# Second cross attention of a two-layer decoder: the copy of the turned queries moves from ScalarE to VectorE, 26 layer norms from VectorE to GpSimd, a factor of a quarter from queries to keys, and maxima are written negated

### What does this kernel compute?

```python
def _fq_sym(x, axis):
    s = jnp.max(jnp.abs(x), axis=axis, keepdims=True) / 127.0
    s = jnp.maximum(s, 1e-08)
    q = jnp.clip(jnp.round(x / s), -127.0, 127.0) * s
    return x + jax.lax.stop_gradient(q - x)

def _fq_unsigned(x, axis):
    s = jnp.max(x, axis=axis, keepdims=True) / 255.0
    s = jnp.maximum(s, 1e-08)
    q = jnp.clip(jnp.round(x / s), 0.0, 255.0) * s
    return x + jax.lax.stop_gradient(q - x)
...
q = (x @ Wq + bq).reshape(1, B * N, H, hd)          # 2048 rows, 16 heads of 16
kv = (cond @ Wkv + bkv).reshape(1, -1, 2, H, hd)    # 512 rows
k, v = (kv[:, :, 0], kv[:, :, 1])
scale = 1.0 / np.sqrt(hd).astype(np.float32)        # a quarter
q = jnp.transpose(q * scale, (0, 2, 1, 3))
...
q = _fq_sym(q, axis=-1)
k = _fq_sym(k, axis=-1)
v = _fq_sym(v, axis=2)
attn = jnp.einsum('bhqd,bhkd->bhqk', q, k)
attn = jax.nn.softmax(attn.astype(jnp.float32), axis=-1)
attn = _fq_unsigned(attn, axis=-1)
out = jnp.einsum('bhqk,bhkd->bhqd', attn, v)
...
return out @ Wp + bp
```

### What was edited?

The copy of the turned queries from PSUM (16 of 128x1024 bf16) is done by VectorE (`dve_q3T`, round 13) and no longer by ScalarE (`act_q3T`). The normalisations of tiles 4 to 15 of s = 4 and of tiles 0 to 13 of s = 5 are done by GpSimd (`pool_norm1`) in the same rounds. The scale of the queries is kept once (`sq`), in the place of a quarter of it and its negative (`sq`, `nsq`, `s4`); the quarter is multiplied into the scales of the keys. The row maxima are written negated, so that the bias takes the positive scale. A name function `xn_of` says which signal a normalisation gives; the hunks left out replace `at("xn", s, t)` by `at(*xn_of(s, t))`.

```diff
--- before.py
+++ after.py
@@ -234,6 +234,10 @@
         def normed(s, t):
             return xall[0 if s == 2 else 1][:, t, :] if s in (2, 5) else xn[:, t % 2, :]
 
+        def xn_of(s, t):
+
+            return ("xn_p" if s == 4 and t > 3 or s == 5 and t < T - 2 else "xn"), s, t
+
         ln_before = {}
 
         def ln_stat(q, s, t):
@@ -255,7 +259,15 @@
                 q.wait_ge(at("ln_t", *before) if before else None)
             q.wait_ge(at("rstd", s, t), at("ve", s, t), *base)
             q.e.tensor_scalar(normed(s, t), x[:, t, :], mv[:, t, 0:1], rstd[:, t:t + 1],
-                              ALU.subtract, ALU.mult).then_inc(*up("xn", s, t))
+                              ALU.subtract, ALU.mult).then_inc(*up(*xn_of(s, t)))
+
+        def pool_norm1(q, s, t, base=()):
+
+            if s not in (2, 5):
+                before = ln_before.get((s, t // 2))
+                q.wait_ge(at("ln_t", *before) if before else None)
+            q.wait_ge(at("rstd", s, t), *base)
+            q.e.tensor_scalar(normed(s, t), x[:, t, :], mv[:, t, 0:1], rstd[:, t:t + 1], ALU.subtract, ALU.mult).then_inc(*up(*xn_of(s, t)))
 
         def ln_stats(q, s, p):
             for t in (2 * p, 2 * p + 1):
@@ -276,7 +288,7 @@
             b, free = banks.take(ring, ("ln", s, p), [("xnT", s, p)])
             q.wait_ge(at("consts", "all"), *free)
             for j in (0, 1):
-                q.wait_ge(at("xn", s, 2 * p + j))
+                q.wait_ge(at(*xn_of(s, 2 * p + j)))
                 for k in (0, 1):
                     mm = q.e.transpose(PS[b][:, 256 * k + 128 * j:256 * k + 128 * j + 128],
                                        normed(s, 2 * p + j)[:, 128 * k:128 * k + 128], idf[:, :])
...
@@ -1483,8 +1495,11 @@
                 e.tensor_scalar(kv_s, kv_am, 1.0 / 127.0, 1e-8, ALU.mult, ALU.max).then_inc(*q.step())
                 yield
                 q.wait_ge(q.chain())
-                e.reciprocal(kv_r, kv_s).then_inc(*up("kv_r", c))
-                for _ in range(9):
+                e.reciprocal(kv_r, kv_s).then_inc(*q.step())
+                yield
+                q.wait_ge(q.chain())
+                e.tensor_scalar(kv_s, kv_s, 0.25, None, ALU.mult).then_inc(*up("kv_r", c))
+                for _ in range(8):
                     yield
                 for o in range(2):
                     q.wait_ge(at("kv_k", c), at("kM0"))
@@ -1565,8 +1580,8 @@
                 self.am, self.qf = wk(16), wk(256)
                 self.Q3 = wk(512, BF).rearrange("p (h c) -> p h c", c=64)
                 self.q3T = [wk(512, BF).rearrange("p (g n) -> p g n", g=8) for _ in range(2)]
-                self.sq, self.nsq = [wk(16) for _ in range(2)], [wk(16) for _ in range(2)]
-                self.rq, self.s4, self.mm, self.nb = wk(16), wk(16), wk(16), wk(16)
+                self.sq = [wk(16) for _ in range(2)]
+                self.rq, self.mm, self.nb = wk(16), wk(16), wk(16)
                 self.se, self.rs = [wk(16) for _ in range(2)], wk(16)
                 self.ee = [wk(1024) for _ in range(3)]
                 self.ei = [wk(512, BF) for _ in range(2)]
@@ -1671,7 +1686,7 @@
 
             def dve_queries(self, q, t):
 
-                e, qf, am, s4, rq = q.e, self.qf, self.am, self.s4, self.rq
+                e, qf, am, sq, rq = q.e, self.qf, self.am, self.sq[t % 2], self.rq
                 q3 = heads(qf, 16)
                 q.wait_ge(at("c1_q", t), *ends(4), at("c1_Q3", t - 1))
                 e.tensor_tensor(qf, PS[banks.of["c1_q", t]][:, 0:256], bq1, ALU.add).then_inc(*up("c1_qf", t))
@@ -1679,13 +1694,11 @@
                 q.wait_ge(at("c1_qf", t), at("kv_Vq"))
                 e.tensor_reduce(am, q3, AX, ALU.max, apply_absolute_value=True).then_inc(*q.step())
                 yield
-                q.wait_ge(q.chain())
-                e.tensor_scalar(s4, am, 1.0 / 127.0, 4e-8, ALU.mult, ALU.max).then_inc(*q.step())
-                yield
                 q.wait_ge(q.chain(), at("c1_exp", t - 2, H - 1))
-                e.tensor_scalar(self.sq[t % 2], s4, 0.25, None, ALU.mult).then_inc(*q.step())
-                e.tensor_scalar(self.nsq[t % 2], s4, -0.25, None, ALU.mult).then_inc(*up("c1_sq", t))
-                e.reciprocal(rq, s4).then_inc(*q.step())
+                e.tensor_scalar(sq, am, 1.0 / 127.0, 4e-8, ALU.mult, ALU.max).then_inc(*up("c1_sq", t))
+                yield
+                q.wait_ge(at("c1_sq", t))
+                e.reciprocal(rq, sq).then_inc(*q.step())
                 yield
                 q.wait_ge(q.chain())
                 e.tensor_tensor(q3, q3, bc(rq, 2, 16), ALU.mult).then_inc(*q.step())
@@ -1695,12 +1708,16 @@
 
             def dve_max(self, q, t, h):
                 q.wait_ge(at("c1_s", t, h), at("c1_nb", t - 1, h), *ends(4))
-                q.e.tensor_reduce(self.mm[:, h:h + 1], PS[banks.of["c1_s", t, h]][:, :], AX, ALU.max).then_inc(*up("c1_mx", t, h))
+                q.e.tensor_reduce(self.mm[:, h:h + 1], PS[banks.of["c1_s", t, h]][:, :], AX, ALU.max, negate=True).then_inc(*up("c1_mx", t, h))
 
             def dve_round(self, q, n):
 
                 q.wait_ge(at("c1_exp", *self.unit(2 * n + 1)), at("c1_at", n - 2))
                 q.e.tensor_scalar(self.ei[n % 2], self.ee[n % 3], MAGIC, MAGIC, ALU.add, ALU.subtract).then_inc(*up("c1_ei", n))
+
+            def dve_q3T(self, q, t):
+                q.wait_ge(at("c1_qt", t), at("c1_s", t - 2, H - 1), *ends(4))
+                q.e.tensor_copy(self.q3T[t % 2], PB[banks.of["c1_qt", t]].rearrange("p (g n) -> p g n", g=8)).then_inc(*up("c1_q3", t))
 
             def dve_on(self, q, t):
                 q.wait_ge(at("c1_rs", t), at("c1_pv", 8 * t + 7), at("c1_ot", t - 1))
@@ -1716,6 +1733,7 @@
                 experts[1].dve_rank_init(q)
                 queries, rank = [self.dve_queries(q, 0)], []
                 steps(queries, 99)
+                self.dve_q3T(q, 0)
                 for i, (t, h) in enumerate(self.rounds):
                     if 1 <= i < self.N + 1:
                         self.dve_max(q, *self.unit(i - 1))
@@ -1732,17 +1750,15 @@
                         e.reciprocal(self.rs, self.se[(t - 1) % 2]).then_inc(*up("c1_rs", t - 1))
                     if h == 10 and 1 <= t < T + 1:
                         self.dve_on(q, t - 1)
+                    if h == 13 and t + 1 < T:
+                        self.dve_q3T(q, t + 1)
                     if h == 14 and 1 <= t < T + 1:
                         q.wait_ge(at("c1_ot", t - 1), at("c1_o", t - 2))
                         e.tensor_copy(self.OnT, halves(PS[banks.of["c1_ot", t - 1]][:, 0:256])).then_inc(*up("c1_OnT", t - 1))
                     if h in (10, 11) and self.ln4(t):
                         ln_stat(q, 4, 2 * self.ln4(t) + h - 10)
-                    if h in (14, 15) and self.ln4(t):
-                        ln_norm1(q, 4, 2 * self.ln4(t) + h - 14)
                     if h in (5, 6) and self.ln5(t) is not None:
                         ln_stat(q, 5, 2 * self.ln5(t) + h - 5)
-                    if h in (7, 8) and self.ln5(t) is not None:
-                        ln_norm1(q, 5, 2 * self.ln5(t) + h - 7, ends(4))
                     if h == 1 and self.ln5(t - 1) is not None:
                         rank.append(experts[1].dve_rank_a(q, self.ln5(t - 1)))
                     if h == 9 and self.ln5(t - 1) is not None:
@@ -1750,10 +1766,6 @@
                     steps(rank)
 
 
-            def act_q3T(self, q, t):
-                q.wait_ge(at("c1_qt", t), at("c1_s", t - 2, H - 1), *ends(4))
-                q.e.copy(self.q3T[t % 2], PB[banks.of["c1_qt", t]].rearrange("p (g n) -> p g n", g=8)).then_inc(*up("c1_q3", t))
-
             def act_exp(self, q, t, h):
                 n = H * t + h
                 q.wait_ge(at("c1_nb", t, h), at("c1_ei", n // 2 - 3), at("c1_rs", t - 2))
@@ -1765,7 +1777,6 @@
                 q.e.copy(self.aT[n % 3], PB[banks.of["c1_at", n]]).then_inc(*up("c1_aT", n))
 
             def scalar(self, q):
-                self.act_q3T(q, 0)
                 for i, (t, h) in enumerate(self.rounds):
                     if 8 <= i < self.N + 8 and i % 2 == 0:
                         self.act_turn(q, i // 2 - 4)
@@ -1777,8 +1788,6 @@
                         ln_copy(q, 4, self.ln4(t - 1))
                     if h == 12 and self.ln5(t) is not None:
                         ln_copy(q, 5, self.ln5(t))
-                    if h == 13 and t + 1 < T:
-                        self.act_q3T(q, t + 1)
 
 
             def pool_Q3(self, q, t):
@@ -1788,7 +1797,7 @@
 
             def pool_nb(self, q, t, h):
                 q.wait_ge(at("c1_mx", t, h), at("c1_sq", t), at("c1_exp", t - 1, h))
-                q.e.tensor_scalar(self.nb[:, h:h + 1], self.mm[:, h:h + 1], self.nsq[t % 2][:, h:h + 1], LN255, ALU.mult, ALU.add).then_inc(
+                q.e.tensor_scalar(self.nb[:, h:h + 1], self.mm[:, h:h + 1], self.sq[t % 2][:, h:h + 1], LN255, ALU.mult, ALU.add).then_inc(
                     *up("c1_nb", t, h))
 
```

(28 more changed lines are left out.)

### What does the profiler show before the change?

The page is one execution under the profiler, slowest core; times in us unless marked ns, Lnnn a source line. Parts: engine busy times, 40 slices in busy tenths (PEclk is TensorE's granted clock), DMA queues, the critical chain, the costliest instruction groups (busy, mean ns, idle before and its releaser), DMA issues.

```text
span 1482.3 us, 25491 instructions
## 1 busy us (share of the span) xinstructions
PE 1209.2 (82%) x8255; PEld 840.4 (57%) x8255; DVE 870.5 (59%) x2380; ACT 674.2 (45%) x1412; POOL 440.5 (30%) x682
## 2 busy tenths in 40 slices
PE   4789998993899999567888778777887848999992
PEld 3467666772466666335666445555555535877651
DVE  3646664674123222257686598999999842644454
ACT  2245444231211111114445499999999932333210
POOL 1000101345400000232332144565666541000276
PEclk8799999996899999759899878988878758999997
DMA  7765752212111111354352200000000013445343
GB/s 147 165 137 125 157 122 98 89 43 79 46 47 44 47 47 39 101 123 113 83 147 48 78 39 1 16 23 23 30 30 29 23 41 109 150 152 155 111 133 119
DMA packets 83197, 122.58 MB, mean 83 GB/s; under 512 B 13638, under 2 KB 71110, under 8 KB 79567
## 3 DMA queue, kind: packets, MB, share of 16 engines
q1 hardware_dynamic: 73852, 95.78, 24.3%
q0 software_dynamic: 9216, 25.18, 5.6%
HBM read 76.73 MB, written 43.78 MB: 81 GB/s over the span
## 4 chain that ended last, share of the span: by engine, by line
PE 48%; issue 16%; ACT 11%; POOL 9%; DVE 7%; DMA 6%; SPq 2%; POOLq 0%; DVEq 0%; ACTq 0%
PE ps L219 14%; PE ps L1070 14%; PE ps L1087 7%; ACT work L1760 6%; DMA W<-q_parts 3%; POOL xs_scratch L1382 3%; ACT work L1765 3%; PE ps L1055 2%; PE ps L1079 2%; PE ps L423 2%; POOL work L1791 2%; POOL rstd L250 1%; DVE work L559 1%; DMA k_parts<-work 1%; PE ps L443 1%
## 5 line engine op out<-in xcount | busy, mean ns | idle before, releaser
L1070 PE MATMUL ps<-W,work 128*128 x628 | 226.8, 494 | 3.9 <-issue 3.7
L1760 ACT ACTIVATE work<-ps,work 128x512 f32<-128x512 f32 x256 | 213.8, 892 | 9.1 <-POOL work L1791 7.4
L1295 DVE TENSOR_TENSOR work<-work,ps 128x128 f32<-128x128 f32 (+1 forms) x118 | 49.7, 422 | 238.7 <-ACT work L1362 238.7
L1698 DVE TENSOR_REDUCE work<-ps 128x1 f32<-128x512 f32 x256 | 173.5, 683 | 24.6 <-PE ps L1607 23.7
L559 DVE TENSOR_REDUCE work<-ps 128x2 f32<-128x512 f32 (+1 forms) x192 | 128.3, 686 | 84.7 <-PE ps L426 84.2
L662 ACT ACTIVATE work<-ps 128x512 f32<-128x512 f32 x192 | 112.9, 601 | 106.4 <-PE ps L446 102.5
L1070 PEld LDWEIGHTS ps<-W,work 128*128 128x128 f32 x628 | 111.5, 192 | 69.8 <-issue 65.0
L1765 ACT COPY work<-ps 128x1024 bf16<-128x1024 bf16 x128 | 143.3, 1119 | 5.0 <-PE ps L1613 4.9
L250 POOL TENSOR_TENSOR rstd<-ve,half 128x1 f32<-128x1 f32 x96 | 56.3, 592 | 278.8 <-DVE ve L246 276.4
L1791 POOL TENSOR_SCALAR work<-work 128x1 f32<-128x1 f32 x256 | 98.8, 386 | 130.5 <-DVE work L1698 116.1
L1607 PE MATMUL ps<-SM,work 128*128 128x512 bf16 x256 | 115.2, 453 | 26.2 <-ACT work L1760 20.7
(11 more groups left out here) (247 smaller groups left out, 2377.5 us busy)
## 6 DMA issues: line engine op xcount, KB each, us to landing
work<-xs_scratch SPq DMA_DIRECT2D x118, 128.0 KB, 2.1
ys_scratch<-work SPq DMA_DIRECT2D x118, 128.0 KB, 1.9
q_parts<-work SPq DMA_DIRECT2D x48, 128.0 KB, 1.7
W<-k_parts SPq DMA_DIRECT2D x48, 128.0 KB
W<-q_parts SPq DMA_DIRECT2D x16, 384.0 KB
W<-in_w_in SPq DMA_DIRECT2D x6, 1024.0 KB, 11.4
W<-q_parts SPq DMA_DIRECT2D x16, 256.0 KB
W<-in_w_out SPq DMA_DIRECT2D x1, 4096.0 KB, 20.2
```

The lines of the kernel that those rows point to most:

```text
L1070: mm = q.e.matmul(PS[bks[c]][:, 0:N], self.XT[s % 2][:, k, :], w[:, k, bass.ds(regs[s] + 512 * c if c else regs[s], N)], start=k == 0, sto ...
L1698: q.e.tensor_reduce(self.mm[:, h:h + 1], PS[banks.of["c1_s", t, h]][:, :], AX, ALU.max).then_inc(*up("c1_mx", t, h))
L1760: q.e.activation(self.ee[n // 2 % 3][:, 512 * (h % 2):512 * (h % 2) + 512], PS[banks.of["c1_s", t, h]][:, :], ACT.Exp, bias=self.nb[:, h:h ...
```

### How fast was the old version?

| what | value |
|---|---|
| time, median of 3 runs | 1489.43 us (1478.64 to 1490.54) |
| profiled execution, its own time | 1484.06 us |
| its span | 1482.3 us |
| mean granted TensorE clock | 0.89 of full speed |
| busy: TensorE / VectorE / ScalarE / GpSimd | 82% / 59% / 45% / 30% of the span |
| second cross attention | about 850 to 1196 us of the span |
| exponentials with their bias (L1760) | 256 of 128x512 |
| row maxima (L1698) | 256 of 128x512 |

### What did the forecast say?

ScalarE was taken to bound the second cross attention (850 to 1196 us), VectorE close behind. Of 17.4 us of copies leaving ScalarE, 12 were kept: 1489.4 - 12 = 1477.5 us, range 1467 to 1487.

### Did it help?

The edit cost 0.88% of the run time.

The changed kernel took 1500.94 us in the median of 10 runs (1494.35 to 1503.75), the kernel before 1487.98 us in 10 runs (1478.64 to 1491.45). The ratio is 1.0088, with a 95% interval of 1.0067 to 1.0109: slower by about 13 us, where 1477.5 us was forecast. The profiled execution after took 1495.86 us, with a span of 1494.0 us, against 1484.06 and 1482.3 us.

The account below looks back on a forecast made before the run.

Parts of the forecast that it names:

- The bound of the stage before: Second cross attention, 850 to 1196 us: ScalarE is the bound, busy 334.34 of 346 us, VectorE 314.74, GpSimd 196.28.
- The gain of the copy: Second cross attention: 16 copies of the turned queries leave ScalarE, 17.4 us busy, of which 12 us are kept as gain.
- coupling and late biases: Second cross attention: ScalarE and VectorE nearly full, coupled by four score banks, plus late biases; 12 of 17.4 us kept.
- VectorE's terms: Second cross attention: copies add 11.1 us at 692 ns each, norms and scale operations leave, negated maximum stays 683 ns; net 311 us.
- what GpSimd's new work costs: Second cross attention: 26 norms of 128x256 at 399 to 1092 ns, 10 to 28 us, with 150 us free on GpSimd.
- The way to slower: Rounds 6 to 8 and 12 to 15: each norm holds its bias 1 us, 26 lost against 17.4 won, about 1498 us.
- the class within 1%: Whole kernel: time within 1% of before, chance 0.58; faster by over 1% had 0.36, slower by over 1% 0.06.

### Why was the prediction wrong?

**The main cause.** The 26 layer norms moved to GpSimd delay the biases, the 128x1 operations that GpSimd makes for each exponential, and in this stage every exponential on ScalarE waits for its bias. With the norms alone put back on VectorE the kernel took 1476.65 us, against 1500.94 as changed and 1486 to 1488 before. By the ratios the norms cost 1.0088 / 0.9937 = 1.5%, about 22.6 us, and the rest of the change gains 0.63%, about 9.4 us; the difference, 13 us, is the measured outcome. That it is the work on GpSimd, and not norms that come later to those who read them, was shown by leaving them on VectorE and having GpSimd make 26 idle ones in the same places: 1509.21 us. Nor is it that GpSimd's norms slow what runs beside them: VectorE's rounding of 128x1024 took 703 ns in the mean before, 716 after and 699 with the norms back, some 2 us for all 128, and a bias itself took 386 ns before and 383 after.

**The bound of the stage before: right.** ScalarE was the bound, with VectorE close behind. Taking the copy of the turned queries from ScalarE, with the norms left on VectorE, brought 1486.59 us down to 1476.65 us.

**The gain of the copy: right in direction, too large.** The forecast took 17.4 us off ScalarE for the 16 copies and kept 12, the rest going to coupling and late biases together. With the norms on VectorE, so with no bias held back by them, about 10 came. The 17.4 was itself too large, since records on ScalarE overlap. The timeline of ScalarE in the kernel before:

```profile
1000.50 1.00 ACT L1760 ACTIVATE work<-ps,work 128x512 f32<-128x512 f32 x1
...
1001.25 1.24 ACT L1765 COPY work<-ps 128x1024 bf16<-128x1024 bf16 x1
...
1002.15 1.03 ACT L1760 ACTIVATE work<-ps,work 128x512 f32<-128x512 f32 x1
```

The exponential shows 1.00 us and the copy (the other one of this shape) 1.24 us, but the next one starts 0.75 and 0.90 us later. The copies of the turned queries within the stage are followed after 0.89 to 0.98 us as well. Taken by starts, 16 copies are 16 x 0.90 = 14.4 us.

**VectorE's terms: right.** The copy took 678 ns there where 692 was read from a like one, and the negated maximum 681 where 683 was. The rewritten scales and maxima by themselves made no difference that the time resolves (ratio 1.0003 with norms and copy both put back).

**The step that failed: what GpSimd's new work costs.** The forecast gave the norms 10 to 28 us on an engine with 150 us free in the stage and took some 5 us off the gain for late biases. They took 34.8 us (26 of 1.34 us in the mean; 10.2 us on VectorE), above the upper end: the operations of like size that the forecast went by were of other kinds. And they cost 22.6 us of time, four times what was kept back. With the gain of the copy as measured and no cost of the norms the kernel took 1476.65 us, so it is this term that the forecast failed by. The 150 us free were a total over the stage, while in rounds 6 to 8 of the odd tiles (a round is one head) GpSimd has three biases, two powers and two scatters. With the two norms of rounds 7 and 8 besides it had hardly a gap for 6.5 us, gave a bias every 2.5 to 2.9 us where ScalarE wants one every 1.2 us, and the four PSUM banks that hold scores did not cover that: ScalarE's waits for the biases, without the one at the head of the stage, rose from 5.6 to 24.1 us, and were 6.2 us with the norms back. The Trainium skill, page "GPSIMD Engine Reference", section "8. Key points", says that elementwise work is about twice as fast on VectorE; for this operation (subtract and multiply with a scalar for each row, 128x256 f32) the measured ratio is 34.8 / 10.2 = 3.4, and the measurement decides.

**The way to slower was named, and given too little weight.** The prediction described biases held back by the norms in rounds 6 to 8 and 12 to 15, at 1498 us, and gave slower by over 1% a chance of 0.06. 1500.94 us came, by that way. At 0.9% slower it lies in the class within 1% (0.58), but by luck of where the line is drawn: the range ended at 1487 us, and its reasons were those of a gain. That 1498 us is so near is in part luck too, since both its terms were too large: 26 us lost where 22.6 were, and 17.4 won where 9.4 were. Of the two places that it named the first is shown: with only the 14 norms of rounds 7 and 8 put back on VectorE the kernel took 1479.26 us, ratio 0.9937, the same as with all 26. The 12 norms of rounds 14 and 15 cost nothing that the time resolves.

**What stays open.** In the profiled execution with only the norms of rounds 7 and 8 put back, which was the slowest of its six, the tiles with norms in rounds 14 and 15 (5 to 11) were 1.5 to 1.8 us longer than with all 26 back, and the one without them was not. So these 12 may cost up to some 8 us. Nor is the slowness of rounds 9 to 15 of the odd tiles only the backlog of rounds 6 to 8: those rounds took 12.8 us as changed, 12.1 with the norms of rounds 7 and 8 put back and 10.7 with all 26. Two of the eight scatters were moved out of rounds 6 and 8, with the work of GpSimd unchanged, and the kernel took 1494.86 us; in the trace the step from the exponential of head 7 to that of head 8 was 1.2 us shorter while heads 9 to 15 grew by 1.5 us, so that the share of the scatters in the delay is not settled. ScalarE's wait for TensorE's turned blocks rose from 4.9 to 11.7 us as well, and fell to 4.8 us with the norms back. TensorE's mean granted clock in the stage was 0.84 of full speed before, 0.78 after and 0.85 with the norms back; whether the lower clock or the late exponentials made that wait was not separated.

### What carries over to other kernels?

An engine that serves every round with a tiny result others wait for has no free time in the sense of its busy share: before giving it work, lay its queue out over the rounds where it is fullest, and compare the gap between two of the tiny results with the pace of the engine that needs them. Take the price of the moved operation on the new engine from the same operation and operand kinds, not from one of like size. And where a change moves several things at once, put each back alone: here a gain of 9 us lay under a loss of 23 us.

### What did the runs show of the hardware?

GpSimd's 128x1 bias takes 0.26 us alone and 0.66 us in the mean (76 cases of the kernel before, 72 of the one after) when its record overlaps VectorE's rounding of 128x1024 f32 to bf16. The timeline, kernel after:

```profile
1070.20 0.26 POOL L1800 TENSOR_SCALAR work<-work 128x1 f32<-128x1 f32 x1 [0.62 <-ACT work L1772]
...
1070.92 0.68 DVE L1716 TENSOR_SCALAR work<-work 128x1024 bf16<-128x1024 f32 x1
1071.09 0.64 POOL L1800 TENSOR_SCALAR work<-work 128x1 f32<-128x1 f32 x1 [0.62 <-DVE work L1711]
```

The second bias ends at 1071.73, 0.13 us after the rounding that it met. Of the 72 in the kernel after, 60 end 0.12 to 0.14 us after the rounding, so it is the rounding's end that sets theirs. The Trainium skill, page "SBUF — State Buffer", section "Who interferes with whom", says that the two engines share a pair of ports, and that while VectorE runs in one of its two-port modes whichever of the two issued first has the pair for its whole instruction and the other is fully blocked; for these biases the trace agrees. They meet it as often before as after, so it is not part of the difference.

The norms meet the roundings too. Of the 26 on GpSimd, 14 take 1.21 or 1.22 us and five 1.48 us. One of the five, with the rounding in it:

```profile
1052.91 1.48 POOL L270 TENSOR_SCALAR W<-x,mv,rstd 128x256 f32<-128x256 f32 x1
...
1053.46 0.68 DVE L1716 TENSOR_SCALAR work<-work 128x1024 bf16<-128x1024 f32 x1
```

In all five the rounding began 0.55 or 0.56 us after the norm and took its usual 0.68 us, and the norm was 0.27 us longer. In five others it began 0.83 to 0.89 us after the norm and was itself the longer one, 0.88 to 0.93 us. So a norm that came first did not always keep the ports for its whole length; here the measurement decides against that part of the rule.

On GpSimd the kind of an operation matters at one and the same size: at 128x256 f32 the clamp with two constants took 399 ns, adding and subtracting a constant 1092 ns (both in the kernel before), and the norm with two scalars for each row 1295 to 1376 ns in the mean.
